# Packing of a cross layer's moments divided between ScalarE and VectorE

## The diff under test

The copies of one half of the fields become a function `pieces`. ScalarE runs it for the first half and also copies the crossed moments (`CROSS`); VectorE runs it for the second half and does the stacking, after a wait for ScalarE's part (`pieces_out`). ScalarE's part, `pack_half(t)`, stands in step t behind `z_move(t-1)`; in the first step it stands behind the last copies of `v` and ahead of `diag`, and in the last ahead of `z_move`. Sizes and addresses of the copies are as before.

```diff
+        def pieces(copy, into, n, c):
+
+            first, second = 32 * 2 * c, 32 * (2 * c + 1)
+            own_at, other_at = c * TS + c * HF, c * TS + (1 - c) * HF
+            upper = slice(LOW, LOW + UPPER)
+            quadrant, slot = ONE_UPPER[c]
+            copy(into[first:first + UPPER, P28:P28 + N28, :], tsum[upper, n, other_at:other_at + N28, :])
+            copy(into[second:second + UPPER, P28 + NU_LAST, :], tsum[upper, n, other_at + N28, :])
+            copy(into[second:second + tri(SMALL), P28 + MU_SMALL:P28 + MU_SMALL + SMALL, :],
+                 tsum[0:tri(SMALL), n, own_at:own_at + SMALL, :])
+            copy(into[second:second + UPPER, P28 + MU_TALL:P28 + MU_TALL + HF - TALL, :],
+                 tsum[upper, n, own_at + TALL:own_at + HF, :])
+            return copy(into[32 * quadrant:32 * quadrant + UPPER, P1 + slot, :], tsum[upper, n, c * TS + ONE, :])
...
-            nc.vector.memset(packs[:, :, :], 0.0).then_inc(dve_own, 1)
-            own += 1
-            eng.wait_ge(dve_own, own)
+            nc.vector.memset(packs[:, :, :], 0.0).then_inc(packs_zero, 1)
...
-                elif not (isinstance(t, int) and t < 1):
+                elif isinstance(t, int) and t < 1:
+                    eng.wait_ge(packs_zero, 1)
+                else:
                     eng.wait_ge(z_full, t)
                 eng.wait_ge(t_out, UNITS * t + UNITS)
-                for c in range(2):
-                    first, second = 32 * 2 * c, 32 * (2 * c + 1)
-                    own_at, other_at = c * TS + c * HF, c * TS + (1 - c) * HF
-                    upper = slice(LOW, LOW + UPPER)
-                    nc.vector.tensor_copy(into[first:first + UPPER, P28:P28 + N28, :],
-                                          tsum[upper, n, other_at:other_at + N28, :])
-                    nc.vector.tensor_copy(into[second:second + UPPER, P28 + NU_LAST, :],
-                                          tsum[upper, n, other_at + N28, :])
...
-                for j, (lo, hi) in enumerate(CROSS):
-                    last = nc.vector.tensor_copy(into[32 * j:32 * j + HF, P1:P1 + hi - lo, :],
-                                                 tsum[FIELD0:ROWS, n, HF + lo:HF + hi, :])
-                last.then_inc(pieces_out, 1)
+                pieces(nc.vector.tensor_copy, into, n, 1)
                 eng.wait_ge(pieces_out, t + 1)
-
                 for dst, src, count in ((HF, TS, HF), (SMALL, TS + HF + SMALL, HF - SMALL), (ONE, TS + ONE, 1)):
                     last = nc.vector.tensor_copy(tsum[LOW:2 * LOW, n, dst:dst + count, :],
...
+            def pack_half(t, n):
+
+                into = packs
+                if isinstance(t, int) and t == TILES - 1:
+                    into = last_packs
+                    eng.wait_ge(last_packs_zero, 1)
+                elif isinstance(t, int) and t < 1:
+                    eng.wait_ge(packs_zero, 1)
+                else:
+                    eng.wait_ge(z_full, t)
+                eng.wait_ge(t_out, UNITS * t + UNITS)
+                pieces(nc.scalar.copy, into, n, 0)
+                for j, (lo, hi) in enumerate(CROSS):
+                    last = nc.scalar.copy(into[32 * j:32 * j + HF, P1:P1 + hi - lo, :],
+                                          tsum[FIELD0:ROWS, n, HF + lo:HF + hi, :])
+                last.then_inc(pieces_out, 1)
...
                 if known and t == 0:
                     v_out(AFTER_V1, PREPS)
+                if known and t == 0:
+                    pack_half(t, n)
                 if not known or t < TILES - 1:
                     for half in range(2):
                         fill_diag(t + 1, 1 - n, half)
                 if known and t == TILES - 1:
                     h1_move(t - 2, i - 1, 1)
+                    pack_half(t, n)
                 if not known or t >= 1:
                     z_move(t - 1, i - 1 + n, 1 - n)
+                if not known or 0 < t < TILES - 1:
+                    pack_half(t, n)
```

More of the change, by code:

```diff
@@ L265, in build @@
         pieces_out, packs_ready = sem("pieces_out"), sem("packs_ready")
+        packs_zero = sem("packs_zero")
         last_packs_zero = sem("last_packs_zero")
```

## The computation

```python
e  = stack([tbl_f[ids[:, f]] for f in range(26)], axis=1)          # (2048, 26, 32)
x1 = einsum('bik,bjk,hij->bhk', e,  e, W1) + b1[None, :, None]     # 128 rows
x2 = einsum('bik,bjk,hij->bhk', x1, e, W2) + b2[None, :, None]
z  = sum(concatenate([x1, x2], axis=1), axis=-1)                   # (2048, 256)
h  = concatenate([z, dense_ctx], axis=1)                           # (2048, 272)
h  = maximum(h @ W_top1 + b_top1, 0)                               # 512
h  = maximum(h @ W_top2 + b_top2, 0)                               # 256
y  = h @ W_top3
```

## The kernel as it stood

| | us |
|---|---|
| median of three runs | 519.16 (516.22 to 520.2) |
| the profiled execution, its own time | 515.0 |
| its span in the profile | 513.2 |
| TensorE (PE) busy | 486.9 (95%) |
| VectorE (DVE) busy | 452.9 (88%) |
| ScalarE (ACT) busy | 259.9 (51%) |
| GpSimd (POOL) busy | 370.3 (72%) |

### Profiler output for the unedited kernel

How to read it: one execution, slowest core, us unless ns; L and a number is a source line. 1 busy time by engine, 2 the same in 40 slices (tenths; PEclk the granted TensorE clock), 3 DMA queues, 4 the chain that set the end, 5 groups by cost and what they waited for, 6 DMA issues and landing times.

```text
span 513.2 us, 13690 instructions
## 1 busy us (share of the span) xinstructions
PE 486.9 (95%) x5314; PEld 479.9 (94%) x5314; DVE 452.9 (88%) x1253; ACT 259.9 (51%) x528; POOL 370.3 (72%) x275
## 2 busy tenths in 40 slices
PE   3998889859999999999999999999999999999987
PEld 3888879859999999999999999999999999999987
DVE  6699979499999999799999899988999898999642
ACT  7966644364535554646353644555364636364401
POOL 5877888878888888787888788877888887721000
PEclk9999799989999999999999999999999999999999
DMA  6542131312231213031312222132412041000000
GB/s 208 166 81 38 14 50 28 50 30 47 24 45 23 49 21 50 13 47 23 44 25 39 29 35 35 30 37 24 45 20 48 12 47 21 12 8 2 1 0 3
DMA packets 30925, 19.58 MB, mean 38 GB/s; under 512 B 5171, under 2 KB 30326, under 8 KB 30761
## 3 DMA queue, kind: packets, MB, share of 16 engines
q1 hardware_dynamic: 22377, 14.73, 11.5%
q0 software_dynamic: 8512, 4.38, 11.2%
HBM read 19.08 MB, written 0.01 MB: 37 GB/s over the span
## 4 chain that ended last, share of the span: by engine, by line
PE 80%; DVE 12%; ACT 2%; DMA 2%; issue 2%; SPq 2%; DVEq 0%; ACTq 0%; POOLq 0%
PE psum L869 34%; PE psum L891 19%; PE psum L910 11%; PE psum L955 4%; PE psum L933 4%; DVE work L637 4%; PE psum L885 3%; DVE onehot L465 2%; PE psum L843 2%; DMA onehot<-in_tbl 2%; PE psum L845 2%; ACT v L710 1%; DVE embT L619 1%; ACT diag L723 1%; PE psum L928 1%
## 5 line engine op out<-in xcount | busy, mean ns | idle before, releaser
L385 POOL DMA_INDIRECT emb<-in_tbl,idx x266 | 367.6, 1382 | 83.9 <-issue 66.1
L869 PE MATMUL psum<-diag,work 128*109 128x108 f32 x2048 | 210.7, 263 | 9.5 <-DVE work L637 8.1
L869 PEld LDWEIGHTS psum<-diag,work 128*109 128x109 f32 x2048 | 204.8, 179 | 10.4 <-DVE work L637 8.7
L739 ACT COPY t_area<-psum 109x432 f32<-109x432 f32 x256 | 132.8, 520 | 120.4 <-PE psum L869 118.7
L637 DVE TENSOR_TENSOR work<-embT 128x32 f32<-128x32 f32 (+12 forms) x416 | 129.3, 386 | 0.0
L723 ACT COPY diag<-embT 32x416 f32<-32x416 f32 x128 | 70.0, 547 | 15.6 <-DVE embT L619 14.1
L891 PE MATMUL psum<-t_area,v 128*128 128x128 f32 x608 | 70.5, 275 | 0.0
L891 PEld LDWEIGHTS psum<-t_area,v 128*128 128x128 f32 x608 | 69.2, 192 | 0.0
L910 PE MATMUL psum<-table_parts,onehot 125*128 125x96 bf16 x1350 | 62.2, 206 | 3.3 <-ACT v L710 1.7
L910 PEld LDWEIGHTS psum<-table_parts,onehot 125*128 125x128 bf16 x1350 | 60.4, 98 | 3.9 <-DVE onehot L465 2.0
L465 DVE TENSOR_SCALAR onehot<-ids_left 125x1280 bf16<-125x1280 bf16 (+1 forms) x150 | 57.9, 457 | 0.5
(11 more groups left out here) (103 smaller groups left out, 456.8 us busy)
## 6 DMA issues: line engine op xcount, KB each, us to landing
ids_all<-in_short_ids SPq DMA_DIRECT2D x15, 625.0 KB
emb<-in_tbl,idx POOLq DMA_INDIRECT x266, 2.5
t_area<-in_L_rec_W SPq DMA_DIRECT2D x1, 1664.0 KB, 7.8
work<-in_W_top SPq DMA_DIRECT2D x2, 512.0 KB, 11.4
onehot<-in_tbl SPq DMA_DIRECT2D x5, 156.2 KB
onehot<-in_tbl SPq DMA_DIRECT2D x5, 125.0 KB
t_area<-in_L_rec_W SPq DMA_DIRECT2D x1, 338.0 KB, 2.7
idx<-in_ids SPq DMA_DIRECT2D x4, 52.0 KB, 1.8
```

Source lines behind the costliest of these rows:

```text
L385: eng.indirect_dma_start(emb[n][:, f * K:(f + 1) * K], None, tables[f], bass.IndirectOffsetOnAxis(ap=idx[:, t * F + f:t * F + f + 1], axis=0),
L739: nc.scalar.copy(dst, src).then_inc(t_out, 1)
L869: last = nc.tensor.matmul(dst[:, :, c * TS:(c + 1) * TS], pairs[:, half, g % HALF, c, :], diag[:, g, :, :], start=True, stop=True)
```

## Forecast, written ahead of the run

The prediction took TensorE to bound the kernel where the change acts. It summed 519.2 + 38 (tiles 2 to 14) + 5 (tile 15) + 3.5 (start) - 4 (recovery) = 562 us, range 550 to 586.

## On the chip

Change in run time: +10.7%.

The changed kernel takes 573.24 us (median of 10 runs, 571.83 to 575.24), the kernel before 518.97 us in the same series. The ratio formed over all fast runs of the series is 1.107, 95% interval 1.1035 to 1.1098 (the two medians alone give 1.105): slower by a tenth, 54.3 us.

The account below looks back on a forecast made before the run.

Parts of the forecast that it names:

- The main cause: Middle tiles: ScalarE's new copies stand ahead of the next tile's unit copies, so TensorE stands still about 2.9 us.
- The length of one wait: Before TensorE's fourth unit: nine ScalarE copies, 5.7 us, delay the first unit copy; TensorE waits about 2.9 us.
- The number of waits: Tiles 2 to 14: 13 waits of 2.9 us, 38 us in all; tile 15 is counted separately.
- Tile 15: Last tile: no lookup between, so its wait is longer by 2.2 us, 5 us in all.
- The cross layers' first matmuls: At the start: ScalarE packs after its last `v` copies, then stacking follows, so `cin` begins about 3.5 us later.
- The recovery that did not come: A lighter VectorE should shrink the 4.68 us wait for pairs and the slow matmuls behind it: minus 4 us.
- The likeliest case: Whole kernel: TensorE's waits added and the recovery taken off, with no clock loss from the stalls: 562 us.
- the rival: TensorE's granted clock falls after 2.9 us waits: 14 stalls cost 24 us more, 586 us; chance 0.25.
- VectorE's relief: Packing copies taken off VectorE, some 4.1 us a tile, are mostly off the path.

## Afterwards

### Why the prediction held, and where its sum was off

**The main cause.** The forecast was that the copies moved to ScalarE would stand in front of the unit copies that free TensorE's PSUM banks, so that TensorE stands still in every tile. That is what happens, and it is shown: the changed kernel took 573.24 us instead of 518.97, TensorE's waits for a unit copy rose from one of 1.45 us to 15 with 38.9 us in all, and with the same copies placed between the next tile's unit copies the kernel took 525.25 us. Of 54.3 us, 48.0 hang on the place of the copies: the stops themselves and the low clock behind them. In the two traces, 57.3 us apart, the waits for unit copies account for 37.5 us and the low clock for 15.9.

**The length of one wait.** The forecast was that nine copies of 5.7 us in all, ahead of the first unit copy, delay TensorE's fourth unit by 2.9 us. The nine copies took 5.6 us (267.70 to 273.32 us), and the fourth unit came 2.81 us later, counted from the start of the lookup ahead of it: 4.85 us (269.07 to 273.92) instead of 2.04 (249.39 to 251.43), by this row of the kernel before:

```profile
249.39 2.21 PE L910 MATMUL psum<-table_parts,onehot 125*128 125x96 bf16 x48
```

The idle time is 2.65 us and not 2.81, since the lookup lasts 2.21 us and its last 0.17 us lie beside the fourth unit only where that follows at once. The Trainium skill, "ScalarE: Activation LUTs", section "What ACT_TABLE_LOAD costs", gives 186 ns + 0.833 ns an element for an ACTIVATE with immediate scale and bias. The plain copies of this trace agree: 1,536 elements took 1.47 us, 128 took 0.29.

**The number of waits.** Thirteen were counted beside tile 15. There were twelve; in tile 2 only 0.31 us came of it, because TensorE itself was late: its first three units took 4.11 us at the low clock instead of 2.46, and the lookup waited 0.66 us for its one-hot rows, while ScalarE packed (113.03 to 118.65 us). Tile 15 waited 4.7 us (forecast 5). The cross layers' first matmuls (`cin` of tile 0), which must wait until ScalarE has packed and VectorE has stacked, waited 3.3 us (forecast 3.5). Waiting for banks grew by 37.5 us in all, where 43 were forecast.

**The recovery that did not come.** Four microseconds were taken off, since a lighter VectorE should shrink the long wait for pairs (VectorE's products) in tile 2. It was 4.68 us before, 4.66 after, and 4.93 with VectorE relieved and nothing else changed. The changed kernel's timeline shows why (VectorE's lookup reduction, its transposes, and TensorE's wait):

```profile
104.99 0.79 DVE L491 TENSOR_REDUCE emb<-psum 128x96 f32<-128x288 f32 x3 [4.18 <-PE psum L928]
```
```profile
111.96 4.11 PE L887 MATMUL psum<-diag,work 128*109 128x108 f32 x24 [4.66 <-DVE work L633]
```

VectorE itself stood idle 4.18 us there, waiting for the lookup's matmuls on TensorE; then came 0.8 us of reduction, 1.8 us of transposes and 4 us of products in series. The row named VectorE as the one waited for, but its load was not what made it late. The kernel before shows the same idle time of 4.18 us ahead of this reduction (at 102.26 us).

**The step that failed: the clock.** The likeliest case left TensorE's granted clock as it was; that the stops bring it to its lower level was a rival, with a chance of 0.25 and 24 us. It happened, behind 9 of the 12 nearly equal waits, behind the 3.3 us wait at the start and in tile 15, and cost 15.9 us (20.2 us lost to the low level, 4.3 us of it in the kernel before). In the trace, 37.3 us of more idleness and 20.0 us of more busy time make the 57.3 us of the span; of the 20.0, 15.9 are the clock, 2.1 are 26 matmuls of the preparation near 11 us (3.27 us in the kernel before, 5.38 in the changed one, at a granted clock that reads 1.00 in both; why is not shown), and the other 2 are by estimate the 0.17 us that no longer lie beside the next unit, 12 times. The forecast of 562 us was 11 us low: 15.9 us of clock and the 4 us of recovery were missing, against 5.5 us of waiting too many and some 3 us by which the measured difference (54.3 us) is smaller than that of the two traces; smaller terms nearly cancel. The time lay in the range only because the range reached to the rival. The forecast held a wait of 1.68 us, behind which the clock stayed up, against one of 4.68 us, behind which it was low. The kernel before had a third case that belongs beside these two. Behind a wait of 1.83 us 24 matmuls took 3.42 us, where the changed kernel needed 2.55 behind 0.99 us, and the clock stood at its lower level:

```profile
50.02 3.42 PE L869 MATMUL psum<-diag,work 128*109 128x108 f32 x24 [1.83 <-DVE work L637]
```
```profile
51.00:52.00 1.00, 1.00 (x11) 1.00 (x10) 1.00 (x5) 0.96 (x3) 0.69 (x2) 0.75 0.07 16
52.00:53.00 1.00, 1.00 (x7) 1.00 (x7) 1.00 (x3) 0.98 (x2) 0.70 (x2) 0.50 0.00 0
```

This row spoke for the rival. That the idleness causes the low clock is shown: with a repeated lookup in the wait, TensorE did 672 matmuls more, the clock stayed at its upper level in tiles 3 to 14, and the kernel took 563.95 us. The Trainium skill, "TensorE: Matmul & The Clock Gate", Part 1 ("The HAM clock gate"), has the two levels and says of the gate that "the default state is throttled, and activity releases the throttle". The traces agree on the two levels, at 0.50 and 1.00, and on the way from the lower to the upper one while TensorE works (0.57 in 306 to 310 us, 1.00 in 310 to 314); which level is the default no run here shows.

**VectorE's relief.** It was called mostly off the path. With 63.8 us of its work left out of the kernel before and ScalarE untouched, the kernel took 515.36 us, 0.7% less (0.3% to 1.0%). So nearly all of VectorE's 88% busy share was work beside TensorE's, not a limit.

**What stays open.** Why three of the twelve equal waits, which ended at 273.92, 400.04 and 495.88 us, were not followed by the low clock. No run tried how long a wait the clock bears here.

### What to carry to other kernels

A nearly idle engine is not a free one: ask what stands behind the new work in its queue and who waits for that. Here ScalarE was half idle, but the only place from which its packing could start in one block lay right in front of the copies that free PSUM banks; cut into pieces and put in the gaps between those copies, the same work nearly vanished (525.25 us against 573.24). It was still no gain over the 518.97 us before, since it relieved an engine that hardly bounds the kernel. And count a wait of the matmul engine twice: by its length, and by what the slower clock behind it may cost, here up to 1.7 us for 2.65 us of wait.

### What the hardware did that was not expected

The low clock came behind waits much shorter than 4.68 us, and the length of the wait alone did not decide it. Behind 2.60 and 2.65 us it came 9 times in 12. With the crossed moments back on VectorE it came behind 2.50 us in tile 15, and already behind a wait of 2.42 us for pairs (8 matmuls in 1.80 us instead of 1.01):

```profile
98.88 1.80 PE L889 MATMUL psum<-diag,work 128*109 128x108 f32 x8 [2.42 <-DVE work L639]
```

Five of the six kernels traced here, all but the kernel before, have a wait of 2.17 to 2.37 us near 55 us; the low clock followed it in one (2.35 us, the same kernel), and in the four others it did not. In the kernel before it came behind 1.83 us. Behind the 0.46 us and 0.61 us waits of two experiments it came in no tile from 3 to 14.

In the changed kernel each episode cost 1.5 to 1.7 us: 5.71 us for 40 matmuls instead of 4.08, 6.48 us for 48 instead of 4.85, both 1.63 us more. That is no fixed price. With the lookup repeated, the episodes at the waits of 4.66 and 4.69 us cost 2.6 and 2.4 us (40 matmuls took 6.39 us), and with VectorE relieved the one at 4.93 us cost 2.3 us.
